# Dequantisation scales turned by TensorE and stored as whole rows, in place of scattered stores

## What was changed

The scales of tiles 0 to 29 are kept in `dpall` until round 61. There TensorE multiplies their 30 columns with a float32 identity, which gives them as 30 rows of 128 in a PSUM bank; VectorE copies the rows to SBUF, and SyncE stores them to `scr_dp` in one transfer of 30 rows in round 62. The last two tiles' columns follow in the same way in down step 1 and are stored in down step 3. The 16 stores of two columns each (256 elements of 4 bytes) are gone. GpSimd's loads of the scales wait for the new stores. The identity and the rows use the memory of `junk`.

```diff
+        identf = at("identf", [128, 128], F32, junk_off)
+        dprow = at("dprow", [128, 128], F32, junk_off + 512)
...
-            def store_dp(i):
-                e.wait_ge(dve_qs, 5 * i + 3)
-                e.dma_start(out=d_dp[2 * i:2 * i + 2].rearrange("t p -> p t"), in_=dpall[:, 2 * i:2 * i + 2],
-                            allow_slow_non_contiguous=True).then_inc(dp_out, 16)
+            def store_dp(first, last, n):
+                e.wait_ge(dve_dprow, n)
+                e.dma_start(out=d_dp[first:last], in_=dprow[0:last - first, :]).then_inc(dp_out, 16)
...
-                if n == 0 and r >= 4:
-                    store_dp(i - 1)
+                if r == 62:
+                    store_dp(0, NT - 2, 1)
...
             store_q(59, 1)
-            store_dp(PAIRS - 1)
             turn_b(1, 0, 1, B12, b12_in)
...
+                if dd == 3:
+                    store_dp(NT - 2, NT, 2)
...
-            e.wait_ge(dp_out, 16 * (PAIRS - 2))
+            e.wait_ge(dp_out, 16)
             load_scales(0)
...
-            e.wait_ge(dp_out, 16 * PAIRS)
             for n in range(4, 64):
                 load_residual(n)
                 if n % 8 == 3 and 1 < n // 8 + 1 < NB:
+                    if n // 8 + 1 == NB - 1:
+                        e.wait_ge(dp_out, 32)
                     load_scales(n // 8 + 1)
...
+            def copy_dprow(rows, bank, n):
+                e.wait_ge(pe_dprow, n)
+                if n == 2:
+                    e.wait_ge(dp_out, 16)
+                e.tensor_copy(dprow[0:rows, :], pb[bank][0:rows, 0:128]).then_inc(dve_dprow, 1)
...
                 if r == 28:
                     mean_sum(DOWN)
+                    e.tensor_copy(identf[:], ident[:]).then_inc(dve_identf, 1)
...
+                if r == 61:
+                    copy_dprow(NT - 2, 4, 1)
...
+                if dd == 2:
+                    copy_dprow(2, 6, 2)
...
+            def turn_dp(first, last, bank, pair):
+                e.wait_ge(dve_identf, 1)
+                e.wait_ge(dve_qs, 5 * pair + 3)
+                e.matmul(pb[bank][0:last - first, 0:128], dpall[:, first:last], identf[:], start=True,
+                         stop=True).then_inc(pe_dprow, 1)
...
+                    if r == 62:
+                        e.wait_ge(dve_dprow, 1)
...
+                    if r == 61 and p == 5:
+                        e.wait_ge(dve_c11, 2 * 61 + 1)
+                        turn_dp(0, NT - 2, 4, PAIRS - 2)
...
+                    if dd == 1 and p == 7:
+                        turn_dp(NT - 2, NT, 6, PAIRS - 1)
```

More of the change, by code:

```diff
@@ L333, in build_program @@
         acc = small("acc", 93)
+        junk_off = sm["o"]
         junk = small("junk", 256)
+        identf = at("identf", [128, 128], F32, junk_off)
+        dprow = at("dprow", [128, 128], F32, junk_off + 512)
         wsc = small("wsc", 24)
@@ L383, in build_program @@
         q_out = [sem("qA_out"), sem("qB_out")]
-        dp_out = sem("dp_out")
+        dp_out, dve_identf, pe_dprow, dve_dprow = sem("dp_out"), sem("dve_identf"), sem("pe_dprow"), sem("dve_dprow")
         wds_in, wd_out = [sem(f"wds_in{j}") for j in range(2)], [sem(f"wd_out{j}") for j in range(2)]
```

## The program it belongs to

```python
def _act_quant(x):
    scale = 127.0 / jnp.clip(jnp.max(jnp.abs(x), axis=-1, keepdims=True), 1e-05)
    return jnp.clip(jnp.round(x * scale), -128.0, 127.0) / scale

def _bitlinear(x, w):                      # w is rounded to -1, 0, 1 times its mean magnitude
    return jnp.einsum('bsi,oi->bso', _act_quant(x), _weight_quant(w))

xn = _layernorm(x)                         # x: (8, 4096, 1024)
h = silu(_bitlinear(xn, w_gate)) * _bitlinear(xn, w_up)     # inner width 4096
ffn = _bitlinear(h, w_down)
g, v, d = xn @ Wg + bg, xn @ Wv + bv, xn @ Wd + bd
attn = _linear_scan(sigmoid(g) * tanh(v), 0.001 + 0.998 * sigmoid(d))
out = x + attn + ffn
```

## Where the time went without the edit

| quantity | value |
|---|---|
| time, three runs | 1789.53, 1800.86, 1945.97 us; median 1800.86 us |
| profiled execution: its own time, and the span of its slowest core | 1814.54 us, 1812.7 us |
| spans of the eight cores | 1782.9 to 1812.7 us |
| PE busy | 1575.5 us (87%) |
| DVE, ACT, POOL busy | 1253.8 us (69%), 960.7 us (53%), 565.1 us (31%) |
| chain that ended last | PE 40%, DMA 21%, DVE 11%, SPq 9%, issue 8%, ACT 6%, POOL 3% |
| DMA packets | 316726, of which 197648 under 512 B; 298.95 MB |
| queue q1 | 294256 packets, 62.0% of 16 engines' span |

### Its profile

The page is one execution under the profiler, slowest core; times in us unless marked ns, Lnnn a source line. Parts: engine busy times, 40 slices in busy tenths (PEclk is TensorE's granted clock), DMA queues, the critical chain, the costliest instruction groups (busy, mean ns, idle before and its releaser), DMA issues.

```text
span 1812.7 us, 31050 instructions; the slowest of 8 cores (1782.9 to 1812.7 us)
## 1 busy us (share of the span) xinstructions
PE 1575.5 (87%) x8870; PEld 871.5 (48%) x8870; DVE 1253.8 (69%) x1789; ACT 960.7 (53%) x1356; POOL 565.1 (31%) x716
## 2 busy tenths in 40 slices
PE   5876978778669899999999998989877589999998
PEld 2332433333224344444433343334335478888887
DVE  4643795889988788888888887878654245544553
ACT  4574877655556677777777777767644000000000
POOL 0132453544202232333354554445432200101000
PEclk9998988899889999999999999999988799999999
DMA  9999779655635787886546565535599999899972
GB/s 298 299 246 283 187 221 311 189 164 174 209 98 65 131 150 157 155 162 120 105 101 128 120 130 139 112 95 128 120 114 234 135 173 191 190 178 171 181 158 75
DMA packets 316726, 298.95 MB, mean 165 GB/s; under 512 B 197648, under 2 KB 258960, under 8 KB 316560
## 3 DMA queue, kind: packets, MB, share of 16 engines
q1 hardware_dynamic: 294256, 249.11, 62.0%
q0 software_dynamic: 13472, 40.38, 9.7%
q10 hardware_dynamic: 8832, 7.49, 2.8%
HBM read 177.35 MB, written 79.18 MB: 142 GB/s over the span
## 4 chain that ended last, share of the span: by engine, by line
PE 40%; DMA 21%; DVE 11%; SPq 9%; issue 8%; ACT 6%; POOL 3%; ACTq 1%; DVEq 1%; POOLq 0%
PE pb L1534 19%; PE pb L1580 18%; SPq L525 5%; DMA scr_q<-qtr 4%; DMA wsum<-wdown 3%; PE pb L1617 3%; DMA wds<-wdown 3%; DMA xt<-xT 3%; DMA scr_wd<-comb 2%; DVE hx L1099 2%; ACT H L1347 1%; DMA xnT<-tr 1%; DMA xin<-x 1%; SPq L472 1%; DMA scr_hT<-xt 1%
## 5 line engine op out<-in xcount | busy, mean ns | idle before, releaser
L1534 PE MATMUL pb<-Wg,xc 128*128 128x512 fp8e4 x1792 | 475.7, 389 | 85.5 <-ACT Vg L1315 31.6
L1534 PE MATMUL pb<-Wu,xc 128*128 128x512 fp8e4 x1792 | 472.6, 387 | 0.8 <-ACT U3u L1324 0.8
L1617 PE MATMUL pb<-xnT,Wa 128*128 128x512 bf16 x1536 | 357.3, 394 | 35.0 <-ACT sg L1398 31.8
L1534 PEld LDWEIGHTS pb<-Wg,xc 128*128 128x128 f16 x1792 | 174.0, 99 | 321.0 <-issue 132.2
L1534 PEld LDWEIGHTS pb<-Wu,xc 128*128 128x128 f16 x1792 | 178.6, 100 | 223.3 <-issue 20.4
L713 POOL TENSOR_SCALAR qtr<-H 128x1024 f16<-128x1024 f32 x122 | 130.3, 1068 | 492.2 <-ACT H L1347 401.1
L1580 PE MATMUL pb<-B,Wd 128*128 128x256 f16 x2048 | 234.4, 276 | 34.3 <-DMA Wd<-scr_wd 28.9
L1617 PEld LDWEIGHTS pb<-xnT,Wa 128*128 128x128 bf16 x1536 | 153.5, 101 | 224.6 <-issue 63.9
L1580 PEld LDWEIGHTS pb<-B,Wd 128*128 128x128 fp8e4 x2048 | 202.3, 99 | 61.4 <-issue 35.6
L1358 ACT ACTIVATE o<-pb 128x512 f32<-128x512 f32 x48 | 28.7, 597 | 378.1 <-PE pb L1580 365.6
L1340 ACT ACTIVATE H<-H,dxg 128x512 f32<-128x512 f32 x192 | 137.5, 716 | 133.9 <-DVE H L959 83.3
(11 more groups left out here) (108 smaller groups left out, 1957.3 us busy)
## 6 DMA issues: line engine op xcount, KB each, us to landing
xin<-x SPq DMA_DIRECT2D x64, 512.0 KB, 6.8
scr_q<-qtr SPq DMA_DIRECT2D x122, 256.0 KB
slot<-wup SPq DMA_DIRECT2D x28, 1024.0 KB, 7.6
slot<-wgate SPq DMA_DIRECT2D x24, 1024.0 KB, 13.9
wds<-wdown SPq DMA_DIRECT2D x64, 256.0 KB
hy<-scr_hT POOLq DMA_DIRECT2D x64, 256.0 KB, 4.8
out<-o SPq DMA_DIRECT2D x64, 256.0 KB, 3.5
wsum<-wdown SPq DMA_DIRECT2D x44, 368.0 KB
```

Of the source, the lines that this page charges most:

```text
L1534: mm = e.matmul(pb[bank][:], xc[i % 2][:, X_SIDE[p], c * 128:(c + 1) * 128], w[:, W_SIDE[p], c * 512:(c + 1) * 512], start=(c == 0 and p i ...
L1617: mm = e.matmul(bank[:], Wa[:, t * 1024 + c * 128:t * 1024 + (c + 1) * 128], xnT[b % 2][:, c, :], start=(c == 0), stop=(c == 7))
```

## A guess before measuring

TensorE was taken to set the pace, waiting on scattered stores from round 30. Gains of 24, 7, 8, 3 and 4 us make 46, less 2 added: 44 us off 1801 us, giving 1757 us, range 1730 to 1789 us.

## Measured

The edit saved 5.0% of the run time.

| | before | after |
|---|---|---|
| median of the timed runs | 1806.95 us (1800.86 us in the three runs shown ahead) | 1712.05 us (1707.63 to 1715.8) |
| profiled execution, span of its slowest core | 1812.7 us | 1711.3 us |
| PE busy | 1575.5 us | 1553.5 us |

The ratio after to before is 0.9504, with a 95% interval of 0.9422 to 0.9587: 5.0% faster, some 90 us. The prediction was 1757 us, 1730 to 1789 us; the direction was right, the size lies outside the range.

A forecast was written before the change was run, and what follows sets the result against it.

The forecast's parts named there:

- The scattered store is what makes TensorE wait: From round 30 on, four rounds take 57.4 and 66.7 us instead of 49.7 us because TensorE waits on the scattered store.
- Its elements hold up whatever shares the queue: The store's issue is only 0.39 us, but transfers sharing its queue stall: a load behind it took 13.42 us.
- 256 elements of 4 bytes: Each old store's 256 elements of 4 bytes were taken as what holds up the transfers sharing its queue.
- The early stretches at 4 us: Before round 30 little waits on a transfer, so the stall stays mostly hidden; removing the stores there gives 4 us.
- The six stretches of rounds 32 to 56 at 4 us each, 24 us: Six four-round stretches like 57.4 us fall some 4 us each towards 49.7 us, not all the way: 24 us.
- the one of 66.7 us behind them at 7 us: The late four-round stretch of 66.7 us, at a granted clock of 0.95, gives 7 us.
- The two late stalls: The 21.47 us stall before the down steps gives 8 us; the last store, with a 20.42 us queue hold, 3 us.
- What the change adds, at most 2 us: Two matmuls of 128 columns, two copies, two short stores and a wait in round 62 cost 2 us in all.
- The rival, that the long rounds come from the weight work in them and not from the store: Only the two late stalls shrink, gaining 10 to 20 us, to about 1785 us; within 2% had chance 0.38.

## Looking back

### Why the prediction was right in its cause and too small in its size

The main cause: before the change each of 16 stores wrote pieces of 4 bytes side by side to DRAM (256 in 1 KB). Such a store landed late (17.2 us after its issue by the median of the seven in rounds 4 to 28, against 3.3 us at most for the same pieces 512 bytes apart at the same places), and the transfers behind it came late too: nearly nothing moved for 4 to 6 us longer in the late rounds, and in the early ones as much data took nearly twice the DMA engines' time. VectorE and ScalarE, working in a fixed order, waited for these transfers and TensorE for VectorE and ScalarE. With such stores put back beside the new way, seven in rounds 4 to 28 cost 27 us and nine from round 32 on 73 us, together 100 us; in that set of runs the new way, with harmless stores of whole rows in their place, was 99 us faster than the kernel before (ratio 0.9453). In its own set the change gave some 90 us (0.9504).

Where a bullet below gives what a stretch came down by, store to store, it is the mean over the eight cores of a profiled execution, from the kernel before to the one with whole rows stored at the old places.

- "The scattered store is what makes TensorE wait": right. It was read from a load of 13.42 us and from slices of 0 to 4 GB/s behind the store. (The reading put these at "some 10 us" around 1268 to 1275 us; there they are 7 slices of 1 us, and the ten slices with no traffic are 1256 to 1265, part of which is quiet behind a harmless store as well.) Sixteen stores of two whole rows at the same places behind the same wait left the time at 1709.13 us, so neither the issue nor the wait for the scales counted.
- "Its elements hold up whatever shares the queue": wrong as to the queue. Issued by ScalarE on its own queue the 16 stores cost 145 us, more than from SyncE, and SyncE's loads took 19.59 and 20.51 us. The Trainium skill, "DMA: Bandwidth & Descriptors", section "Rules for kernel authors", says that spreading transfers over issuing engines gains no bandwidth since all run on the same 16 DMA engines; this run agrees, as moving the stores freed nothing.
- "256 elements of 4 bytes" as the reason: only partly. The same 256 pieces were free at 64 bytes apart (ratio 0.9439) and at 512 bytes apart (0.9483), and 128 pieces of 8 bytes side by side were free (0.9481), but 128 pieces of 4 bytes side by side cost 80 us (0.9883). So of the forms tried, those with pieces of 4 bytes that are neighbours cost time, and no other. The Trainium skill, "DMA: Bandwidth & Descriptors", section "Specifications", puts line rate at transfers of 512 B and more, and says that below it a read-modify-write is done. No run here shows that step itself, and small size alone was not what cost, since the spread pieces were as small.
- The early stretches at 4 us: this step failed. The words were that before round 30 little waits on a transfer, so the stall stays mostly hidden. Rounds 2 to 30 came down by 19.3 us between the traces of before and after, the stretches from store to store by 22.7 us, and the seven stores put back cost 27 us. ScalarE was summing magnitudes of down weights in rounds 4 to 25, and its wait for that load (23.8 us in six waits with the early stores back) passed straight to TensorE (21.3 us in six waits). The trace of before has these waits too, 22.5 us in nine, and a stretch between two early stores of 56.7 us at a granted clock of 0.94; the one early stretch that the prediction showed, 49.7 us at 1.00, was one of the short ones.
- The six stretches of rounds 32 to 56 at 4 us each, 24 us, and the one of 66.7 us behind them at 7 us: too small. Store to store they gave 40.7 us (6.8 us each) and 10.1 us. The step was that they would not come down all the way to 49.7 us, as ScalarE and VectorE are busy for 40 and 45 us of four rounds. They came down to 49.6 us with those two as busy as before: being busy for eight or nine tenths of a stretch did not hold TensorE up once no transfer was late. Two errors met here: 57.4 us, taken for the usual length, was the longest of the six on that core (their mean is 55.2 us), and too little was taken off. The granted clock was 0.97 in rounds 30 to 58 before, where TensorE idled for 36.6 us, 1.00 after, and 0.97 again in the trace with the late stores put back; of the 43.3 us of these rounds 12.4 us are TensorE's shorter busy time.
- The two late stalls, 8 us for the one ahead of the down steps and 3 us for the last store: the largest miss beside the early one. The stretch from the store of round 60 to the last store came down by 22.9 us, and all that lies behind it by 8.2 us. In the first down steps TensorE's wait for the down weights went from 28.9 to 16.1 us. A transposing load that held SyncE's queue for 20.42 us was taken for nearly harmless.
- What the change adds, at most 2 us: nothing speaks against it. It adds four matmul passes and two copies of 0.27 us each, and the stores alone account for the 99 us; a cost of 2 us is below what the runs resolve.
- The rival, that the long rounds come from the weight work in them and not from the store: it fell. The weight work is the same after (VectorE busy 320.67 us in rounds 30 to 58, before 316.24 us) and the rounds are short.

The terms summed to 46 us, less 2 us for what is added. Store to store they measure 22.7 + 40.7 + 10.1 + 22.9 + 8.2 = 104.6 us, the whole difference of the mean spans (1803.0 and 1698.4 us), every one of them above its forecast. Cut at the loads instead, rounds 2 to 30, 30 to 58, the last rounds and the first down steps of the profiled pair of before and after give 19.3 + 43.3 + 17.6 + 15.2 = 95.4 us, and a further 5.6 us of that pair lie ahead of any old store and were not made by it.

### What to carry to other kernels

The issue of a transfer doesn't price it (0.38 us here), nor does when its packets show as sent: look at its time from issue to landing, at what moves in the ten microseconds behind it, and add up the waits behind every one of its kind, in every stretch, not only where the chain shows one. A column that has to become a DRAM row is better turned on TensorE and stored whole; where there is no engine time for that, writing pieces of 8 bytes, or padding the scratch so that pieces of 4 bytes lie 64 bytes apart, cost nothing here. Where a stretch missed the pace of its busiest engine only because transfers came late, all of the gap came back here, and the granted clock with it.

### What the runs showed of the hardware that was not expected

- Writes of 4 bytes side by side to DRAM, 256 or 128 of them in one store, cost some 6 us (100 us over 16 stores) and 5 us (80 us over 16) each; 256 pieces 64 or 512 bytes apart, and 128 pieces of 8 bytes side by side, cost nothing that can be measured (some 10 us is what an interval allows). In the late rounds the packets show as sent within 2 us of the issue in both the harmful and the harmless form; the hold-up shows in the store's landing (17.2 us by the median of the seven harmful ones in rounds 4 to 28, 1.8 to 3.3 us for the spread ones there) and in what follows. The step that makes neighbouring pieces of 4 bytes slow was not found.
- The hold-up crosses queues: stores on ScalarE's queue delayed loads on SyncE's. The Trainium skill, "DMA: Bandwidth & Descriptors", section "Back-pressure in remote DMA", tells of stalled writes that stall the other queues of the same DMA engine, for transfers between cores; these are stores to DRAM, and the run looks alike. Whether the DMA engines or the memory behind them were the place was not told apart.
- In the kernel before, VectorE once stood for 8.8 us between rounds 30 and 58 for something the profile can only name "remote", and VectorE and ScalarE for 6.5 us each in the rounds behind them. Such waits are also there with the late stores put back (4.8 and 4.5 us) and with the stores on ScalarE's queue (up to 13.0 us), and in none of the kernels whose stores are harmless, though not with the early stores or those of one column either. What they wait for stays open.
- The cost of one column (80 us) is not half of that of two (100 us); why not wasn't tried.
